# Routing stage of a graph layer: ranks from one scan and two bf16 products per group, in another order, with the shares made once

**Trace summary.** One profiled execution on the slowest core, in us unless ns is written; L12 is line 12 of the kernel. 1 busy time (PEld: TensorE's weight loads), 2 busy tenths in 40 slices (PEclk: granted clock), 3 DMA queues, 4 the chain that ended last, 5 costly groups with the idle time before them and its releaser, 6 DMA issues. The chain is left out here.

```text
span 2465.0 us, 40045 instructions
## 1 busy us (share of the span) xinstructions
PE 1703.0 (69%) x8110; PEld 1281.2 (52%) x8111; DVE 1736.6 (70%) x3986; ACT 1408.9 (57%) x4644; POOL 1365.3 (55%) x1293
## 2 busy tenths in 40 slices
PE   3798851116677666777776667765772999999965
PEld 1344431103354444555544445543762899999954
DVE  6988999984588777888766666666872454444468
ACT  2555543322787877879787877785440334344344
POOL 2444420006777777777777777750475566666521
PEclk9999985557677777768788898888555999999988
DMA  6333420014455555554754454532456333333354
GB/s 198 133 146 148 173 105 0 0 67 128 142 166 191 158 195 162 160 187 136 223 165 145 143 153 143 150 104 83 141 81 87 94 106 106 103 105 105 98 173 149
DMA packets 173333, 323.66 MB, mean 131 GB/s; under 512 B 34435, under 2 KB 108720, under 8 KB 173182
## 3 DMA queue, kind: packets, MB, share of 16 engines
q1 hardware_dynamic: 110750, 172.84, 21.8%
q0 software_dynamic: 54176, 140.57, 19.8%
q10 hardware_dynamic: 8256, 8.68, 1.7%
HBM read 248.04 MB, written 73.94 MB: 131 GB/s over the span
## 5 line engine op out<-in xcount | busy, mean ns | idle before, releaser
L953 POOL DMA_INDIRECT big<-feat_d,pair_idx x832 | 819.1, 985 | 279.9 <-issue 186.1
L980 ACT ACTIVATE big<-big 128x64 f32<-128x64 f32 x3328 | 800.4, 333 | 0.8
L1079 PE MATMUL wide<-big 128*128 128x260 f32 x1664 | 610.7, 486 | 203.0 <-DVE big L1380 175.6
L1380 DVE TENSOR_TENSOR big<-big,wide 128x260 f32 x832 | 351.3, 422 | 229.6 <-PE wide L1079 130.1
L1079 PEld LDWEIGHTS wide<-big 128*128 128x128 f32 x1664 | 326.9, 230 | 301.3 <-ACT big L980 170.2
L313 ACT ACTIVATE big<-big 128x896 f32<-128x896 f32 (+2 forms) x153 | 136.9, 895 | 174.0 <-DVE big L538 158.8
L2072 PEld LDWEIGHTS p_h<-xT,w_sb 128*128 128x128 f32 x1808 | 221.9, 194 | 5.7
L2072 PE MATMUL p_h<-xT,w_sb 128*128 128x128 f32 x1808 | 222.3, 277 | 0.0
L2083 PE MATMUL p_o<-w_sb,hT 128*128 128x256 f32 x904 | 213.9, 379 | 1.1 <-DVE w_sb L2021 1.1
L1962 POOL DMA_INDIRECT moe_d<-x_out,x_to x113 | 130.1, 1151 | 138.0 <-DVE x_idx L2001 97.6
L2021 DVE COPY w_sb<-big 128x1024 f32 x113 | 78.5, 694 | 175.9 <-PE p_o L2083 175.9
(11 more groups left out here) (328 smaller groups left out, 2935.0 us busy)
## 6 DMA issues: line engine op xcount, KB each, us to landing
big<-code_d SPq DMA_DIRECT2D x52, 512.0 KB
kv_d<-big SPq DMA_DIRECT2D x49, 512.0 KB, 2.7
X<-kv_d SPq DMA_DIRECT2D x12, 2048.0 KB, 11.7
big<-in_L_ffn_w_dram SPq DMA_DIRECT2D x32, 512.0 KB, 10.8
b_sb<-in_L_ffn_b_dram SPq DMA_DIRECT2D x113, 128.0 KB, 3.0
big<-feat_d,pair_idx POOLq DMA_INDIRECT x832
big<-moe_d SPq DMA_DIRECT2D x7, 1792.0 KB, 10.0
feat_d<-feat_sb SPq DMA_DIRECT2D x49, 130.0 KB, 2.7
```

Source lines behind the costliest of these rows:

```text
L953: nc.gpsimd.indirect_dma_start(out=rows[:, n // SB % RB, n % SB, :], out_offset=None, in_=m["feat_d"], in_offset=bass.IndirectOffsetOnAxis ...
L980: ins = nc.scalar.activation(rows[:, b, s, cols], rows[:, b, s, cols], ACT.Copy, scale=rows[:, b, s, HF + h:HF + h + 1])
L1079: nc.tensor.matmul(sums[s % RING][:, 0:HF + H], onehot[:, s // GP % 2, s % GP, :], rows[:, b, s, :], start=True, stop=True).then_inc(summe ...
L1380: nc.vector.tensor_tensor(of, of, sums[s % RING][:, 0:HF + H], ALU.add).then_inc(added, 1)
```

**Starting point.**

| | us |
|---|---|
| median of 3 runs | 2469.3 |
| lowest and highest run | 2467.67, 2469.64 |
| the profiled execution, whole time | 2466.78 |
| its span, first to last instruction | 2465.0 |
| routing, from its first instruction to the first of the experts | 1707.3 to 1908.3 |

**Reference program.**

```python
x = x + gnn(xn, ...) + mix(xn, ...)
y = layernorm(x)
gate_logits = y @ gate_w + gate_b                  # 6250 x 16
topk_vals, topk_idx = jax.lax.top_k(gate_logits, 2)
topk_w = jax.nn.softmax(topk_vals, axis=-1)        # the two shares
moe = sum over the two chosen experts of topk_w * expert(y)
x = x + layernorm(y + moe) * gamma + beta
```

**Patch.**

- `both` and `sofar` become bf16, with a column for each expert and tile and one more per expert for what came from the groups before. The seven additions become one scan (`tensor_tensor_scan`) over 128 elements, whose second operand `onward` is zero at each expert's first column, so that the sum starts anew there. The last column is copied into the next group's first one.
- `below` and `ones` become bf16, and `rank` is two products of 112 columns per group.
- TensorE makes the ranks of group g-1 ahead of the tiles of group g.
- VectorE's order becomes: finish(0), scales(0), and then for each g: finish(g+1), scales(g+1), choose(g), put(g). For g = 0, scales(1) stands behind choose(0).
- ScalarE normalises two tiles and then alternates one normalised tile with one copy. The store of `Y` is issued behind the fifth copy.
- The difference of the two best logits is kept in `share` for all groups. One `exp` and three operations over all 49 tiles, behind the routing loop, make the shares.

```diff
-            for g in range(GROUPS):
-                if g >= 2:
-                    weigh(g - 2)
-                roots(g)
-                normalise(g)
-                copies(g)
-            weigh(GROUPS - 2)
-            weigh(GROUPS - 1)
+            for g in range(GROUPS):
+                roots(g)
                 act.wait_ge(scaled, g + 1)
                 if g >= 2:
                     act.wait_ge(y_stored[g % 2], 16 * (g // 2))
+                normalise(g, 0)
+                normalise(g, 1)
                 for s in range(GT):
+                    if s + 2 < GT:
+                        normalise(g, s + 2)
+                    copy(g * GT + s)
+                    if s + 3 == GT:
+                        store(g)
+            act.wait_ge(difference, GROUPS)
+            nc.scalar.activation(share[:, 1, :], share[:, 1, :], ACT.Exp).then_inc(weight, 1)
...
             def rank(g):
                 pe.wait_ge(chosen, g + 1)
-                for s in range(GT):
-                    out = p_place[g % 2][:, s * NE:(s + 1) * NE]
-                    nc.tensor.matmul(out, below[:], both[:, g % 2, s, :], start=True, stop=False)
-                    last = nc.tensor.matmul(out, ones[:], sofar[:, g % 2, s, :], start=False, stop=True)
-                last.then_inc(counted, 1)
+                out = p_place[g % 2][:, 0:NE * GT].rearrange("p (e t) -> p e t", t=GT)
+                nc.tensor.matmul(out, below[:], both[:, g % 2, :, 1:GT + 1], start=True, stop=False)
+                nc.tensor.matmul(out, ones[:], sofar[:, g % 2, :, 0:GT], start=False, stop=True).then_inc(counted, 1)
 
             for g in range(GROUPS):
+                if g:
+                    rank(g - 1)
                 for s in range(GT + 1):
                     if s < GT:
                         turn(g * GT + s)
                     if s:
                         gate(g * GT + s - 1)
-                if g:
-                    rank(g - 1)
...
-                chain(nc.vector.tensor_tensor(both[:, par, :, :], hot[:, 0, :, :], hot[:, 1, :, :], ALU.add))
-                for s in range(GT):
-                    chain(nc.vector.tensor_tensor(sofar[:, par, s + 1, :], sofar[:, par, s, :], both[:, par, s, :], ALU.add))
-                chain(nc.vector.tensor_copy(sofar[:, 1 - par, 0, :], sofar[:, par, GT, :]))
-                dve.sem_inc(chosen, 1)
+                chain(nc.vector.tensor_tensor(both[:, par, :, 1:GT + 1].rearrange("p e t -> p t e"), hot[:, 0, :, :], hot[:, 1, :, :], ALU.add))
+                nc.vector.tensor_tensor_scan(sofar[:, par, :, :].rearrange("p e t -> p (e t)"), onward[:].rearrange("p e t -> p (e t)"),
+                                             both[:, par, :, :].rearrange("p e t -> p (e t)"), 0.0, ALU.mult, ALU.add).then_inc(chosen, 1)
+                nc.vector.tensor_tensor(share[:, 1, t], top[:, 1, :], top[:, 0, :], ALU.subtract).then_inc(difference, 1)
+                if g + 1 < GROUPS:
+                    dve.wait_ge(chosen, g + 1)
+                    if g >= 1:
+                        dve.wait_ge(counted, g)
+                    chain(nc.vector.tensor_copy(both[:, 1 - par, :, 0], sofar[:, par, :, GT]))
...
-            for g in range(2):
-                finish(g)
-                scales(g)
+            finish(0)
+            scales(0)
...
             for g in range(GROUPS):
+                if g + 1 < GROUPS:
+                    finish(g + 1)
+                    if g:
+                        scales(g + 1)
                 choose(g)
-                if g + 2 < GROUPS:
-                    finish(g + 2)
+                if g == 0:
+                    scales(1)
                 put(g)
-                if g + 2 < GROUPS:
-                    scales(g + 2)
```

**Effect.** The kernel now needs 0.54% less time.

The changed kernel takes 2455.17 us in the median of 13 runs (2449.85 to 2462.37), the kernel before 2467.82 us in 13 runs beside them (2461.80 to 2475.71). The ratio is 0.9946, 95% interval 0.9934 to 0.9957: 13.3 us faster, between 10.6 and 16.3. The profiled execution of the changed kernel took 2450.17 us, its span is 2448.1.

What follows compares the result with a forecast made beforehand. GpSimd's train of 98 scatters ends the stage, set by first places and stalls. Start 14.9 + wait 3.2 - stalls 2.3 - landing 1.5 = 14.3 us; 2453.5 us predicted, between 2452.5 and 2455.0, range 2447 to 2462.

Steps and rivals of the forecast that it cites:

- The start of the train: GpSimd's first of 98 scatters in the routing stage: at 1738.7 instead of 1753.56, 14.9 us earlier.
- ScalarE's order: Group 0's first copy on ScalarE stands behind three normalised tiles instead of seven: 2.5 us earlier.
- The scan: VectorE's choice: seven additions and a copy (1.43 + 0.17 us) become one scan of 0.41 us, bounds 0.20 to 0.8.
- The turn and the waits: VectorE's turn per group falls from 20.98 to 17.9 us, so GpSimd's 3.16 us wait for places goes.
- The rival in which TensorE's queue becomes the loop: Tiles, ranks and square root wait on each other behind the choice; turn 24.4 us, time about 2477 us; chance 0.03.
- The stalls: Scatters slowed beside VectorE's finish: five instead of four, mean 3.0 us each, 14.9 us in all, bounds 11.8 to 18.1.
- 3.61 - x: Stall per finish; x is time from its first long operation's start to a scatter meeting it: 2.35 to 3.61 us.
- The rival with no stalls: VectorE's finish does not slow the scatters: train of 123.4 us, time about 2444 us; chance 0.01.
- The landing: GpSimd's final wait for the last scatters, 4.45 us before: 1.5 us added for the loads' traffic, bounds 0 to 11.
- the list lands late: Rival: last scatters land within the late loads' traffic, up to 11 us come back, 2456 to 2464 us; chance 0.13.
- a wait over 10 us: Sign that the forecast is wrong: GpSimd waits this long for the list's landing after the last scatter.
- the weights bind: Rival: late weight loads stretch by 20 us and are waited for, gain gone, 2466 to 2470 us; chance 0.05.

Runs made afterwards that it cites:

- e_oldact: Changed kernel with ScalarE's old order: each tile normalised right ahead of its transposes' copies, the store ahead of the copies; 2452.74 us in one run.
- e_rankbehind: Changed kernel with one part undone: TensorE makes the ranks of a group behind the next group's tiles again; 2478.18 us in one run.
- the PSUM kernels: Changed kernel with bias and reciprocals in PSUM for two VectorE operations of finish: alone 2446.74 us in one run, with early late-expert loads too 2439.32 us.
- e_best: Changed kernel with late expert loads issued as their room comes free, and bias and reciprocals read from PSUM; 2439.32 us, ratio to before 0.9892.
- e_freed: Changed kernel with each late expert load issued once the finish that frees its columns is over; 2449.48 us, ratio to before 0.9902.
- e_f32: Changed kernel's new order with the old arithmetic, seven additions and fourteen f32 products for the ranks; 2472.81 us in one run.

**Why the prediction was right, and where it was not.**

**The time** lies 1.7 us from the predicted 2453.5, inside the range; the gain is 13.3 us where 14.3 were predicted, from a median of before that came 1.5 us lower in more runs. The working was less good than that: one term was much too small, and a part of the timed gain was not found in the stage. That the total came so near is luck as far as these runs show.

**The start of the train** was right, and so were its steps. 14.9 us were predicted, 14.86 came. ScalarE's order was put at 2.5 us; `e_oldact` gives 2.52 (33.90 against 31.38). The scan was put at the 0.41 us of the earlier trace rows and takes 0.42. Two small errors cancel: the strided bf16 write into `both` takes 0.65 us where 0.28 was taken, and the ranks with their wait 0.60 (1728.89 to 1729.49) where 1.0 was.

**The turn and the waits** were right: 17.9 us predicted, 17.74 measured, and the 3.16 us wait of the earlier trace rows is gone. One turn of VectorE, which answers to the earlier trace rows:

```profile
1799.47 0.42 DVE L1812 TENSOR_TENSOR_SCAN sofar<-onward,r_both 128x128 bf16<-128x128 bf16 x1
...
1800.43 0.28 DVE L1826 TENSOR_TENSOR place<-p_place,place_base 128x112 f32<-128x112 f32 x1 [0.29 <-PE p_place L1731]
...
1817.21 0.42 DVE L1812 TENSOR_TENSOR_SCAN sofar<-onward,r_both 128x128 bf16<-128x128 bf16 x1
```

The rival in which TensorE's queue becomes the loop did not come. `e_rankbehind` shows what a queue on TensorE can cost, though the other way round, with the ranks behind the tiles: a wait of 5.04 us instead of 0.29, and a train that ends 20.2 us later.

**The stalls** were right in number, five clusters of three, and a little too long: 14.9 us were predicted for the excess of the train over its undisturbed 123.4, 13.3 came, because a cluster costs about 2.5 us and not 3.0. The formula for it, 3.61 - x, is 0.1 us too long on its own rows: with x = 0.18 it gives 3.43, where the three scatters of the earlier trace rows add up to 3.33. The three scatters that answer to the earlier trace rows:

```profile
1802.48 2.02 DVE L1763 TENSOR_TENSOR big<-big,recip 128x1792 f32<-128x1792 f32 x1
...
1803.49 1.85 POOL L1655 DMA_INDIRECT list_d<-pair_i,place_i  x1 [0.30 <-issue]
...
1804.54 2.03 DVE L1765 TENSOR_TENSOR big<-big,bias 128x1792 f32<-128x1792 f32 x1
...
1805.65 1.75 POOL L1655 DMA_INDIRECT list_d<-pair_i,place_i  x1 [0.31 <-issue]
...
1806.60 2.02 DVE L1766 SCALAR_TENSOR_TENSOR X<-big,X 128x1792 f32<-128x1792 f32 x1
...
1807.71 1.75 POOL L1655 DMA_INDIRECT list_d<-pair_i,place_i  x1 [0.30 <-issue]
```

The prediction took the mean over all points at which a scatter may meet VectorE. Four of the five clusters meet it at the same point, with the first slow scatter at 1.85 us. An argument, not a run: each slow scatter here ends 0.83 or 0.84 us after the VectorE operation that it met, so a cluster sets GpSimd's scatters to VectorE's time, and with a turn of 17.74 us each time the next cluster meets VectorE where this one did.

The rival with no stalls fell, as the rows had spoken against it, and the PSUM kernels add the cause. The Trainium skill, "SBUF — State Buffer", section "Who interferes with whom", says that a VectorE instruction with at most one SBUF input, outside the modes that use both ports, does not contend with GpSimd and that one with two contends where GpSimd reads SBUF. Both halves fit the rows of `e_best`: 0.96 us beside an operand in PSUM, 2.36 beside two in SBUF. What the page infers for descriptor generation, that `tensor_tensor` doesn't stall it, does not fit these scatters (1.75 to 1.85 us above); the measurement decides.

**The landing** is the step that failed. The prediction added 1.5 us, "nearest to the tail", within bounds of 0 to 11; 9.55 came in the profiled pair and 8.5 in the mean of two pairs. Its argument was that the loads move nearly as far ahead as the train, 12.7 against 15.7 us. They moved 13.06 and the train 17.33, so the two lost 4.3 us to each other, not 3.0. More weighs that it took the loads' tail from one execution. There the loads ended 1.4 us ahead of the train; in the second profile of the same kernel they ended 8.7 us behind it. Shifted by 13.1 us, these two ends fall at 170.9 and 181.1 of the stage, both behind the train's new end of 168.1, so that by either the list would have waited for the loads; they ended at 183.3 and 185.5. In the mean of the two pairs the starts account for 4.2 of the 8.5 us. The other 4.3 are the longer way from the first load to the gather (69.0 and 73.3 us before, 74.3 and 76.7 after), no more than lies between the two profiles of before: whether the change lengthened the loads is open. `e_freed` shows what was to be had, a wait of 4.44. So the mechanism of the rival "the list lands late" came about, in size near its upper bound, though the time did not come out in its 2456 to 2464; and the sign of warning that the prediction named for it, a wait over 10 us, is there. The rival "the weights bind" did not come: the first weights are copied behind 0.59 us of idleness that no transfer ended.

**Why the time is right all the same.** By the two pairs of profiles the stage gives 8.75 us where 14.3 were predicted. The timed gain is 13.3 (10.6 to 16.3), and the other 4.6 us lie outside the stage. There the same profiles show 3.9 us ahead of it (it begins at 1704.0 in the mean of the two after, at 1707.9 before), in code that is the same and in a spread of 12 us over all executions, and 1.8 behind it (552.9 against 554.7). Whether more than chance lies in these is open: two profiles of each kernel don't settle it. The prediction has no term for them, and they cover what the landing took; without them the gain would have been 8.75 us and the time some 2459.

**What to carry to other kernels.**

When the train that ends a stage is shortened, ask for each queue beside it when it ends, not only when it starts: here the weight loads ended about when the train did, in one profile ahead of it and in one behind, and took back half of what the train had gained; issuing them as their room comes free cost a few lines and returned it. A wait read from one execution may be that execution's luck: a second profile of the kernel before had twice the landing wait. An order and the arithmetic under it are one change: placing right behind choosing lost time with slow ranks (`e_f32`) or with fast ranks in the wrong place of TensorE's queue (`e_rankbehind`), and brought the train's end 9.4 us forward with both. Where GpSimd's scatters run beside long VectorE operations, put one operand of these into PSUM.

**What the runs showed of the hardware.**

- An elementwise VectorE operation of 128 x 1792 f32 with both operands in SBUF stretched scatters of 0.95 us to between 1.67 and 2.68 us; with one operand in PSUM it held up none, and took the same 2.02 us itself.
- A sum of two f32 operands written as bf16 with a stride took 0.65 us for 112 elements, where the other operations of that size beside it take 0.27 to 0.28.
- The same fourteen loads of 512 KB took from 58.7 to 83.3 us beside the scatters, in kernels that differ in other places, and 63.1 and 73.3 us in two profiles of one kernel; why is open. The list that the scatters write landed within 2.3 us of the loads' last packet wherever they ended behind the train, and 4.0 to 4.4 us behind the last scatter in kernels where they were away or early.
